# The first quarter's long FIR and gates computed inside the front stage, and the setup weights issued from one queue

## What was changed

Five things are done.

- Setup: ACT issues the four tiles of `x` and nothing else. SP issues `c`, `wmod`, and then all 21 weights, with those of `g.weights` last.
- Front: in iteration -1 PE computes the long FIR of units 0 to 3 (`long_fir(f)`, 256 matmuls) into the banks `ps_r` and `ps_s`, which the delta rule does not use before i = 0, and ACT copies the four results to `g.y0` (`keep_fir`). PE's first `ps_r` of the delta rule waits for the last copy.
- Front: the logits of units 0 to 3 stay on chip (`g.sm0`) and are not stored. In iteration 14 DVE shifts them (`shift_logits`) and ACT applies its functions; in iteration 15 DVE finishes the gates (`weigh_gates`) and multiplies `g.y0` by its gate in one operation of 128x2048.
- Back: no gates, FIR or `gate_long` of quarter 0, and no load of its logits. `WoB` on DVE stands behind the six operations of unit 0.
- Memory for this: three `x` buffers become two, four `TT` buffers two (`D_T`), `dense` shares its tile with a square, and `heads_k` shares its tile with the gates. Waits that go with it are in the diff.

The diff, cut:

```diff
-D_K, D_Q, D_KT, D_W, D_KG, D_T, D_A = 3, 6, 6, 5, 5, 4, 4
+D_K, D_Q, D_KT, D_W, D_KG, D_T, D_A = 3, 6, 6, 5, 5, 2, 4
...
         @block.sync
         def _(sp):
             sp.dma_start(c_in[:, :], a.c).then_inc(c_ready, 16)
             sp.dma_start(wmod[:, :], a.wmod).then_inc(c_ready, 16)
-            for n in range(2, NG):
-                sp.dma_start(x_in[:, n, :, :], a.x_rows(n)).then_inc(x_sem[n], 16)
-            for dst, src in weights[::2]:
+            for dst, src in weights:
                 sp.dma_start(dst, src, allow_slow_non_contiguous=True).then_inc(w_in, 16)
...
         @block.scalar
         def _(act):
-            for n in range(2):
+            for n in range(NG):
                 act.dma_start(x_in[:, n, :, :], a.x_rows(n)).then_inc(x_sem[n], 16)
-            for dst, src in weights[1::2]:
-                act.dma_start(dst, src, allow_slow_non_contiguous=True).then_inc(w_in, 16)
...
+            def keep_fir(f):
+                need(act, s["y_ps"], f)
+                act.activation(g.y0[:, :, :, :].rearrange("p t b c -> p (t b) c")[:, :, 8 * f:8 * f + 8],
+                               fir_bank(f)[:, :].rearrange("p (c n) -> p n c", c=8), ACT.Copy).then_inc(s["y_kept"], 1)
...
+            def long_fir(f):
+
+                need(pe, s["fir_ready"], 0)
+                need(pe, s["v_turned"], 3)
+                need(pe, s["y_kept"], f - 2)
+                for c in range(8 * f, 8 * f + 8):
+                    for q in range(NQ):
+                        out = fir_bank(f)[quad(q), (c - 8 * f) * 64:(c - 8 * f + 1) * 64]
+                        pe.matmul(out, g.fir[quad(q), c, 1, :], v_cols[quad(q), c, :], start=True, stop=False, skip_group_check=True)
+                        last = pe.matmul(out[:, NB:], g.fir[quad(q), c, 0, :], v_cols[quad(q), c, 0:3 * NB], start=False, stop=True, skip_group_check=True)
+                last.then_inc(s["y_ps"], 1)
...
                 if d is not None:
+                    if d == 0:
+                        need(pe, s["y_kept"], 3)
                     need(pe, s["kg_ready"], d)
...
+                if i == NCH - 2:
+                    need(dve, s["gl_ps"], NCH - 1)
+                    need(dve, s["sm_halved"], 3)
+                    shift_logits(dve, then, g, g.gate0, g.floor0, g.top0, g.sm0[:, :, :, :].rearrange("p t b n -> p (t b) n")).then_inc(s["shifted"], 1)
+                if i == NCH - 1:
+                    need(dve, s["q_root"], 0)
+                    then(dve.reciprocal(g.nq0[:, :], g.nq0[:, :]))
+                    need(dve, s["gates_exp"], 0)
+                    then(weigh_gates(dve, then, g.gate0, g.floor0, g.top0, g.nq0))
+                    need(dve, s["y_kept"], 3)
+                    by_head4 = lambda x: x[:, :, :, :].rearrange("p t b (g d) -> p (t b g) d", d=DH)
+                    dve.tensor_tensor(by_head4(g.y0), by_head4(g.y0), g.gate0[:, :, 1:2].broadcast_to([P, 4 * NI, DH]), ALU.mult)
...
-            sp.dma_start(sm_all[:, 0:4, :, :], a.logits[0:4].rearrange("t p n -> p t n")).then_inc(sm_q[0], 16)
             load_unit(0)
...
-            gates_before(0)
-            gates_after(0)
-            for f in range(4):
-                gate_long(0, f)
-            need(dve, s["ga_ps"], 0)
-            for c, ps in enumerate(ps_ga):
-                dve.tensor_tensor(WoB[:, 4 * c:4 * c + 4, :], ps[:, :].rearrange("p (b d) -> p b d", d=D), g.Wo[:, :].unsqueeze(1).broadcast_to([P, 4, D]), ALU.mult)\
-                   .then_inc(s["WoB_ready"], 1)
```

More of the change, by code:

```diff
@@ L141, in stage_setup @@
         block = stack.enter_context(nc.Block())
-        weights = g.weights + [(Wqkv[:, n, :], w) for n, w in enumerate(a.Wqkv)] \
+        weights = [(Wqkv[:, n, :], w) for n, w in enumerate(a.Wqkv)] \
             + [(taps_row[:, n, :], w.rearrange("(u o) k -> u (o k)", u=1).broadcast_to([P, D * TAPS])) for n, w in enumerate(a.taps)] \
-            + [(W2[:, :, :], a.fus_W2.rearrange("(m p) n -> p m n", p=P)), (floor_W[:, :], a.floor_W), (Wb[:, :], a.Wb)]
+            + [(W2[:, :, :], a.fus_W2.rearrange("(m p) n -> p m n", p=P)), (floor_W[:, :], a.floor_W), (Wb[:, :], a.Wb)] + g.weights
         @block.sync
@@ L381, in stage_front @@
         square = [k.sb(f"f_square{n}", [P, W]) for n in "kq"]
-        dense = k.sb("f_dense", [P, W])
+        dense = square[0]
         hid = [k.sb(f"f_hid{m}", [P, W]) for m in range(2)]
@@ L471, in _ @@
                     store(a.s_tok, m, s_tok[m % 2][:, :], s_out)
+                if m is not None and m >= 4:
                     need(sp, s["sm_halved"], m)
@@ L478, in _ @@
                         store(a.v_tok, t, v_of(t), v_out)
-                n = tile(i + 8)
-                if n is not None and n >= 3:
+                n = tile(i + 7)
+                if n is not None and n >= 2:
                     load_x(n)
@@ L563, in _ @@
                     for m in range(4):
-                        last = act.activation(xh[:, m, :], x_in[n % 3][:, m, :], ACT.Identity, bias=shift[:, m:m + 1], scale=rstd[:, m:m + 1])
+                        last = act.activation(xh[:, m, :], x_in[n % 2][:, m, :], ACT.Identity, bias=shift[:, m:m + 1], scale=rstd[:, m:m + 1])
                     last.then_inc(s["xh_ready"], 1)
@@ L750, in solve, with then @@
                     dve.tensor_tensor(M[:, :, m + 1:, 0:cols], M[:, :, m + 1:, 0:cols], tmp, ALU.add).then_inc(s["solved"], 1)
+            done = 0
+            def then(*ins):
+                nonlocal done
+                done += len(ins)
+                for x in ins:
+                    x.then_inc(s["gate_step"], 1)
+                dve.wait_ge(s["gate_step"], done)
             by_head = lambda x: x[:, :].rearrange("p (n d) -> p n d", d=DH)
@@ L1073, in _ @@
             pe.matmul(ps_r1[0:NB, 0:RH], g.mod[:, SB_, :], g.rw1[:, :], start=True, stop=True).then_inc(s["rb_ps"], 1)
-            for f in range(2):
-                for half in range(2):
-                    long_fir(0, f, half)
             for b in range(NB):
@@ L1079, in _ @@
             last.then_inc(s["ga_ps"], 1)
-            for f in range(2, 4):
-                for half in range(2):
-                    long_fir(0, f, half)
             for i in range(LAST):
@@ L1163, in gate_long, with gates_after @@
-            def gate_long(j, f):
-                need(dve, s["y_ps"], 4 * j + f)
-                need(dve, s["gates_ready"], j)
+                need(dve, s["gates_ready"], j - 2)
+                need(dve, s["prod_step"], 3 * (4 * j - 5) + 2)
+                need(dve, s["y_ready"], 4 * j - 9)
+                shift_logits(dve, then, g, gate[j % 2], floor, top, sm_of(j)).then_inc(s["shifted"], 1)
+            def gates_after(j):
+                need(dve, s["q_root"], j - 1)
+                then(dve.reciprocal(nq[:, :], nq[:, :]))
+                need(dve, s["gates_exp"], j - 1)
+                weigh_gates(dve, then, gate[j % 2], floor, top, nq).then_inc(s["gates_ready"], 1)
@@ L1207, in _ @@
                     dve.tensor_tensor(acc[t % 2][:, :], acc[t % 2][:, :], by_o[:, :], ALU.add).then_inc(s["acc_ready"], 1)
+                if t == 0:
+                    need(dve, s["ga_ps"], 0)
+                    for c, ps in enumerate(ps_ga):
+                        dve.tensor_tensor(WoB[:, 4 * c:4 * c + 4, :], ps[:, :].rearrange("p (b d) -> p b d", d=D), g.Wo[:, :].unsqueeze(1).broadcast_to([P, 4, D]), ALU.mult)\
+                           .then_inc(s["WoB_ready"], 1)
                 if m is not None:
```

142 lines of the change are left out of this document (84 added, 58 removed).

## The computation

```python
mod = (_silu(L0_c) @ L0_wmod).reshape(L0_c.shape[0], 6, 1, -1)
sa, ca, ga, sb, cb, gb = (mod[:, 0], mod[:, 1], mod[:, 2], mod[:, 3], mod[:, 4], mod[:, 5])
h = _layernorm(x, axis=-1) * (1 + ca) + sa
x = x + ga * _L0_attn_ref(h, ...)
h = _layernorm(x, axis=-1) * (1 + cb) + sb
x = x + gb * _L0_ffn_ref(h, ...)
```

```python
local_short = _fir(v_direct, fir_short_w)          # 3 taps
local_long = _fir(v_direct, fir_long_w)            # 31 taps
floor = jax.nn.sigmoid(hs @ floor_W + floor_b) * CMAX
fus = jax.nn.gelu(hs @ fus_W1 + fus_b1, approximate=False) @ fus_W2 + fus_b2
p_value = jax.nn.sigmoid(fus[..., 3]) * (1.0 - floor)
ctx = jax.nn.softmax(fus[..., :3], axis=-1) * (1.0 - p_value)[..., None]
o = ctx[..., 0, None] * local_short + ctx[..., 1, None] * local_long + ctx[..., 2, None] * delta_out + p_value[..., None] * v_direct
```

## The kernel as it stood

| | us |
|---|---|
| median of 3 runs | 1094.88 (1090.1 to 1096.59) |
| the profiled execution, its own time | 1092.34 |
| its span, first to last instruction | 1090.6 |
| busy in the span: PE / DVE / ACT / POOL | 798.0 / 743.3 / 454.5 / 201.5 |

### One profiled run, no edit

The page is one execution under the profiler, slowest core; times in us unless marked ns, Lnnn a source line. Parts: engine busy times, 40 slices in busy tenths (PEclk is TensorE's granted clock), DMA queues, the critical chain, the costliest instruction groups (busy, mean ns, idle before and its releaser), DMA issues. The chain is left out here.

```text
span 1090.6 us, 40949 instructions
## 1 busy us (share of the span) xinstructions
PE 798.0 (73%) x18289; PEld 495.7 (45%) x18289; DVE 743.3 (68%) x1612; ACT 454.5 (42%) x864; POOL 201.5 (18%) x223
## 2 busy tenths in 40 slices
PE   2689859999898999988664575989877056666560
PEld 2244335555555555656664473545422034444440
DVE  4355988989899989989885149999995624222320
ACT  3497736556656655554110113566575111001000
POOL 2000000000000000000000000111111068887875
PEclk9999979999999999998766666989887579778775
DMA  3410111111110101101000092445452034444432
GB/s 102 83 40 26 36 36 33 45 40 38 38 38 23 38 28 38 38 28 38 14 14 13 27 295 80 112 108 125 106 131 54 20 98 84 71 82 74 72 37 24
DMA packets 86440, 66.13 MB, mean 61 GB/s; under 512 B 18504, under 2 KB 72952, under 8 KB 86264
## 3 DMA queue, kind: packets, MB, share of 16 engines
q1 hardware_dynamic: 72524, 53.90, 17.9%
q0 software_dynamic: 11264, 8.40, 5.8%
q10 hardware_dynamic: 2476, 1.22, 0.4%
HBM read 36.33 MB, written 27.15 MB: 58 GB/s over the span
## 5 line engine op out<-in xcount | busy, mean ns | idle before, releaser
L652 PE MATMUL ps_p<-hT,Wconv 128*128 128x512 f32 x384 | 191.8, 629 | 7.2 <-PEq L114 7.1
L750 DVE TENSOR_TENSOR f_L<-f_L,f_prod 128x60 f32<-128x60 f32 (+14 forms) x240 | 121.2, 505 | 8.3
L747 DVE TENSOR_TENSOR f_prod<-f_L 128x60 f32<-128x60 f32 (+14 forms) x240 | 118.7, 495 | 6.0
L652 PEld LDWEIGHTS ps_p<-hT,Wconv 128*128 128x128 f32 x384 | 70.3, 196 | 81.6 <-issue 75.5
L1365 POOL DMA_INDIRECT out_dram<-y,slot_row x64 | 101.2, 1582 | 28.3 <-issue 18.3
L1414 ACT ACTIVATE act_g<-pe_g 128x512 f32<-128x512 f32 x32 | 17.4, 594 | 167.4 <-PE pe_g L1392 141.0
L1382 PE MATMUL pe_x<-ident,got 128*128 128x128 f32 x64 | 15.8, 394 | 89.0 <-DMA got<-xh_dram,slot_row 89.0
L502 POOL COPY f_v_pad<-f_v_pad 128x32 f32<-128x32 f32 x15 | 4.4, 295 | 395.3 <-ACT f_v_pad L581 395.3
L1443 DVE SCALAR_TENSOR_TENSOR y<-pe_y,slot_w,gb_rows 128x128 f32<-128x128 f32 x64 | 18.0, 344 | 79.5 <-DMA out_dram<-y,slot_row 68.3
L1356 POOL DMA_INDIRECT got<-xh_dram,slot_row x64 | 62.1, 971 | 54.0 <-POOLq L1245 34.8
L632 PE MATMUL ps_a<-f_TT,f_r 32*32 32x64 f32 x2048 | 42.2, 250 | 34.0 <-DVE f_L L798 19.4
(11 more groups left out here) (256 smaller groups left out, 1808.7 us busy)
## 6 DMA issues: line engine op xcount, KB each, us to landing
w<-in_L_ffn_w_dram SPq DMA_DIRECT2D x48, 128.0 KB
s_tok_dram<-f_s_tok SPq DMA_DIRECT2D x16, 256.0 KB, 2.0
o_tok_dram<-f_o_tok SPq DMA_DIRECT2D x16, 256.0 KB, 2.0
b_s_in<-s_tok_dram SPq DMA_DIRECT2D x16, 256.0 KB, 2.9
b_o_in<-o_tok_dram SPq DMA_DIRECT2D x16, 256.0 KB, 3.1
b_x_in<-_attn_hidden_states_dram SPq DMA_DIRECT2D x64, 64.0 KB, 2.2
out_dram<-b_x SPq DMA_DIRECT2D x64, 64.0 KB, 1.8
xh_dram<-b_xh SPq DMA_DIRECT2D x64, 64.0 KB, 1.8
```

Source lines behind the costliest of these rows:

```text
L652: last = pe.matmul(ps[:, :], g.Wconv[:, which, tap, :], tokens(t, tap), start=(tap == 0), stop=(tap == TAPS - 1))
L747: dve.tensor_tensor(tmp, M[:, :, m + 1:, m:m + 1].broadcast_to([P, 2, rows, cols]), M[:, :, m:m + 1, 0:cols].broadcast_to([P, 2, rows, col ...
L750: dve.tensor_tensor(M[:, :, m + 1:, 0:cols], M[:, :, m + 1:, 0:cols], tmp, ALU.add).then_inc(s["solved"], 1)
```

## Measured

The edit saved 3.0% of the run time.

| | before | after |
|---|---|---|
| median, us | 1095.16 of 4 runs (1090.1 to 1096.59) | 1061.41 of 4 runs (1058.12 to 1062.89) |
| the profiled execution, its own time | 1092.34 | 1061.58 |
| its span | 1090.6 | 1059.8 |
| busy PE / DVE / ACT / POOL | 798.0 / 743.3 / 454.5 / 201.5 | 795.0 / 743.3 / 457.0 / 201.7 |
| mean granted clock | 0.856 | 0.869 |

The ratio is 0.9696, 95% interval 0.9657 to 0.9734. The engines' busy times differ by at most 3 us; what went is standing time. I cut each span at five rows: A, the first `ps_p<-hT,Wconv` on PE (the front starts); B, the first `b_ps_r<-rw,mod` on PE (the back starts); C and D, the first and the last of DVE's 16 `b_sq<-b_sq,pf_sq`; E, the first MAX8 (the route).

What follows compares the result with a forecast made beforehand. Engines standing still together in the setup, at PE's hole in the front and at the back's start were taken as the bound; 1092.34 - 7.0 - 2.0 - 23.8 = 1059.5, plus half of the median's 2.5, gave 1061 us, range 1053 to 1073.

Steps and rivals of the forecast that it cites:

- Setup, 7.0: Setup: with ACT issuing only `x`, its square root comes 7.42 us earlier; gain 2.6 to 7.4, taken as 7.0.
- The 5.2 us: Setup: by the skill's rule, ten issues at 0.52 us leave ACT; the result would be 1.8 us higher.
- FIR in the front, +2.0: Iteration -1: 8.1 us of FIR hide in PE's 12.23 us hole, `u_ps` gets faster; gain 2.0, range +2.7 to -2.6.
- Gates in the tail, 0: Front's iterations 14 and 15: DVE's waits of 8.55 and 10.13 us take the gates; cost 0, at most 10.1.
- Back, 23.8: Back's start: without gates and FIR ahead of unit 0, DVE's L1221 comes 23.8 us earlier, or 1.5 less.
- the rival of the loads: Back's start: unit 0's data land only with all queued loads, leaving a gain of 1.7 us; 1083 us, chance 0.06.
- The sum: Whole kernel: gains of 7.0, 2.0 and 23.8 us taken off the profiled 1092.34 give 1059.5.
- The 1.25: Whole kernel: half of the 2.5 us by which the median exceeds the profiled execution, added to reach 1061.
- The rival "all weights from one queue": Setup: weights issued from one queue become the new wait, up to 4.8 us; 1065 us, chance 0.13.

Runs made afterwards that it cites:

- e12: The kernel before run once more with nothing changed: median 1092.12 us, ratio 0.9989.
- e2: The kernel before with twelve useless 128x512 matmuls in PE's hole ahead of iteration 0's `u_ps`: median 1087.48 us, ratio 0.9942.
- e10: The changed kernel with all weights still on one queue, but in the order of the kernel before: one run, 1060.47 us.
- e9: The changed kernel with every second weight issued on ACT's queue again, behind `x`: median 1068.84 us, ratio 0.9794.
- e6: The changed kernel with the front's FIR matmuls reading 64 neighbouring columns instead of columns 32 apart: one run, 1060.13 us.
- e3: The changed kernel with the gates of quarter 0 and their product made at the back's start: median 1067.18 us, ratio 0.9779.
- e4: The changed kernel with the FIR of quarter 0 left in the back: median 1084.14 us, ratio 0.9918.

## Afterwards

### Why the prediction was right, and where its steps were not

Predicted were 1061 us in 1053 to 1073; measured were 1061.41. The steps:

- **Setup, 7.0.** Measured 7.20 against the profiled execution, by the steps given: square root at 6.89 for 6.67, `band` at 21.39 for 21.2, no wait for weights. Its cause was half named: about 3 us were `floor_W`'s long issue on ACT, which e12 and e2 don't have, and 3.9 to 4.3 are plain issuing on ACT. The Trainium skill, page "DMA: Bandwidth & Descriptors", section "Issuing engines are not separate DMA queues", says that what is saved by issuing from several engines is the sequencer's time; e10 and e9 agree with it, since ACT's time (7.0 us for ten weights in e9) and nothing else moves A. The 5.2 us that the prediction worked out by it were nearer to the executions without the long issue than its own 7.0.
- **FIR in the front, +2.0.** Measured 2.0 at `f_attn` (133.34 against 131.35; 2.5 from `u_ps` on, as `u_ps` stood 0.5 later behind A), but the term under it was wrong: 8.1 us of work priced by another group's 1.99, where it takes 4 x 3.24 = 13.0. By 8.1 a hole of 4.1 was to stay and `u_ps` to come near 2 us all the same. e6 shows that case nearly, with 5.85 left, and there the clock is at its lower level, `u_ps` takes 3.64 and the gain is nil. Two errors cancelled, which was luck: the FIR is dearer, and for that reason the hole is closed.
- **Gates in the tail, 0.** Right: the holes took them, and e3 puts their worth in the back at 6.3.
- **Back, 23.8.** Measured 23.79 from B to C. But the four profiles of the old back's start lie at 31.0 to 34.8, so the gain is 20.8 to 24.6, by PE's one stop of 0.36 to 3.75 us in the old back; e4 and e3 part it into 18.8 and 6.3 (together 25.1, the parts overlap by 1.3). The first load landed in time (`b_acc` 3.4 us behind the stage's start for the 3.86 reckoned), `WoB` came at 623.87 behind PE's products, 7.7 for 7.2, and DVE waits for no load in units 1 to 3 (PE stands 4.6 us for quarter 1's `v`, and DVE doesn't feel it); the rival of the loads falls.
- **The sum.** 32.8 were predicted and 30.8 came in the two profiles; C to D explains the difference, and e12 that it is scatter. The 1.25 that was put on top of the profiled execution's time made up for more than half of it. That 1061 and 1061.41 lie so close is partly luck: some 3 us of the setup's 7.0 were an event of that one execution, and some 4 us of its C to D were lucky the other way.
- **The rival "all weights from one queue"** had a delay of up to 4.8 us in front of `band`. There was none: the longest single issue on SP took 0.88 us, `floor_W` above.

### What to carry to other kernels

Where a stage can't start without its own small preparations, price the chain that it puts on each engine, and move the links into holes that the stage before leaves on the same engine: here 23.79 us came back of the 23.8 reckoned. Work put into a hole of TensorE should close it: rests of 5.85 and 1.91 us were paid for by the matmuls behind them, rests of 0.74 and less were not, and faster work in the hole (e6) gave less there than slow work. Before sizing a term by one profile, take a second one of the same kernel: here one event of 3 us and one lucky stretch of 4 stood in the first, and they had opposite signs.
